# A decoder layer on one core: where the next batch's transposes and compression stand in a turn

## The chip, the cores and the metric

The kernel runs on one core of a Trainium2 chip. The core's engines work side by side, each through its own instruction queue in order: TensorE (PE in the profile; PEld is its weight load), VectorE (DVE), ScalarE (ACT), GpSimd (POOL) and the DMA queue SyncE (SP). They wait for one another through semaphores alone. The metric is the device time of one execution in microseconds (us), the median of three runs.

## The reference

One pre-norm decoder layer over 4 batches of 512 rows of 512 values: x plus latent attention of the normalised x, plus a gated state-space scan of a context, plus an MLP whose weights are rounded to MXFP4.

```python
cq = t5_norm(xn @ w_dq) * gamma_q; q = cq @ w_uq            # 16 heads, 96 plain + 32 rotated
ckv_kr = xn @ w_dkv; ckv = t5_norm(ckv_kr[..., :128])       # 4 key groups, 64 plain + 64 rotated
x1 = x + softmax(causal(q @ k.T / sqrt(128))) @ v @ w_o
u = silu(conv4(ctx @ in_proj.T)); dt = softplus(dt_proj(x_proj(u)))
state_t = state_t-1 * exp(dt_t * A) + dt_t * u_t * B_t       # 16 states, scanned over 512 steps
x2 = x1 + (sum_n C_n * state_n + D * u) * silu(norm(x1))
out = x2 + gelu(norm(x2) @ q4(up) + b) @ q4(down) + b
```

## The kernel before

`decoder_kernel` does attention and scan of all batches, `mlp` the rest. Each batch is one `turn`: a loop that is written out over n from FIRST = -4 to LAST = 47. Steps 0 to 31 are the attention units: unit n belongs to key group g = n // 8 and to query tile qt = n % 8 // 2, works on two heads, and has (qt + 1) * 128 keys, so units 24 to 29 run from 128 to 384 keys. In a step each engine emits its part for several units in flight: TensorE the scores of unit n (`score`), the spread of the inverse sums (`spread_inverse`), the values of n-4 and n-3 (`values`), the transposes of the probabilities of n-2 (`transpose_probs`); VectorE the row maximum of n (`row_max`, L1094); ScalarE the exponentials of n (`exps`, L842) and the evacuation of the transposes of n-2 (`probs_evac`). The scan's 16 states are spread over n = -2 to 33 by STEP_AT: VectorE alternates `feed` (L1118) and `scan` (L1126), ScalarE gives the decays (L854), GpSimd multiplies each scanned state by its C row (L1346) and adds it to y by an accumulating DMA (L1354).

Steps 32 to 47 end the turn: `half_tile` (L709) multiplies by w_o in eight halves of output tiles at the steps in HALVES, VectorE's `add_attention` (L1058) adds them to the stream and takes row statistics. In the same steps `next_batch` starts batch i+1 on every engine: the context projection (32, 33), the transposes of the normalised stream (`stream_transposed`, L658, step 34), the compression by w_dq and w_dkv (`compress`, L670, 35 and 36), whose result ScalarE copies into `comp`; the convolution of four taps (first tap ScalarE L930, the others VectorE L1151), tanh and `silu` that give u; `x_proj` (L680, 39), `split_bc`, `dt_proj` (40, 41); `compressed_norm` (L1216 on, step 40), its power on GpSimd, the normalisation of `comp` (L947, ScalarE, 44), its transposes (L730, 44) and copies; the softplus (L1181 to L1196) and the step widths du (L1201, 47). The stream of batch i+1 gets its statistics (`stream_stats`, L1048) at NORM_AT = 24 and is normalised on ScalarE at NORM_AT + 4 (`stream_norm`, L890). The prologue runs `next_batch` for batch 0 over 32 to 47 alone.

Steps -4 to -1 are the front of a turn: ScalarE's first decays, its gate of the previous batch (`gate`: normalise L890, tanh L903), the key copies (into `k_sb`), the v copy, `take_u` (y = D * u), the nope copies; TensorE's rope, key, v and nope projections (`project_rope`, L753, L759, L560); VectorE's row moments, `feed` and `scan` of state 0, `rotate` (L1086 to L1089), `gate` (L1069, L1072) and `second_zeros` (L1207, waits for `take_u`).

Two lists set who waits for whom on PSUM: `sc_uses` gives the order of uses of the four banks SC, in two halves, and `sc_free` waits for the evacuation of the use before in the same half; `tr_uses` and `tr_free` do so for the two banks TR.

```python
sc_half = [k % 2 for k in range(len(sc_uses))]                                    # L401
act.wait_ge(*av_done(i, UNITS))                                                   # L926, ahead of the first tap
```

Of the kernel before, what the change touches and what calls it, by code (L numbers as in the profile page):

```python
# [12 lines left out]
B, S, D = 4, 512, 512  # L13
# [21 lines left out]
HALVES = [UNITS + k for k in (5, 6, 10, 11, 12, 13, 14, 15)]  # L35
WO_TILES = ((0,), (1, 2), (3,))
NORM_AT = UNITS - 8
# [132 lines left out]
def decoder_kernel(nc, x, ctxT, w_in, w_uq_nope, w_uq_rope, w_uq_swap, w_ukv, w_o, vectors,  # L170
# [15 lines left out]
    with both, outer:  # L186
# [12 lines left out]
        with mem:  # L199
# [56 lines left out]
            comp = probs[:, :, :, :].rearrange("p k e s -> p (k e s)")[:, 0:NT * (2 * CQ + KR)].rearrange("p (t c) -> p t c", t=NT)  # L256
# [161 lines left out]

            def free(eng, i, uses, at):

                sig, count, turns = uses[at][2]
                eng.wait_ge(*sig(i, count, turns if at >= 0 else turns - 1))

            def sc_free(eng, i, kind, n):
                at = sc_place[kind, n]
                free(eng, i, sc_uses, next(k for k in range(at - 1, at - len(sc_uses), -1) if sc_half[k] == sc_half[at]))
# [22 lines left out]
            tr_uses += [("xt", c, (xt_evac, c + 1, 1)) for c in range(ND)]  # L449
# [6 lines left out]
            def tr_free(eng, i, kind, n):  # L456
                at = tr_place[kind, n]
                free(eng, i, tr_uses, at - 2 if at >= 2 else max(k for k in range(len(tr_uses)) if k % 2 == at) - len(tr_uses))
# [4 lines left out]
            def _(sp):  # L463
# [28 lines left out]
                def next_loads(b, after):  # L492
# [4 lines left out]
                    sp.wait_ge(*xt_done(b, ND))  # L497
# [46 lines left out]
            def _(pe):  # L544
# [105 lines left out]
                def stream_transposed(i, b):  # L650

                    pe.wait_ge(*xn_ready(b, 1))
                    if not in_turn(i):
                        pe.wait_ge(w_loaded[0], NW[0])
                    for c in range(ND):
# [18 lines left out]
                def x_proj(i, b):  # L674

                    pe.wait_ge(*u_ready(b, 1))
                    sc_free(pe, i, "xp", 0)
# [36 lines left out]
                def next_batch(i, n, b):  # L714
                    if n in (UNITS, UNITS + 1):
                        context_proj(i, b, n - UNITS)
                    if n == UNITS + 2:
                        stream_transposed(i, b)
                    if n in (UNITS + 3, UNITS + 4):
                        compress(i, b, n - UNITS - 3)  # L720
# [4 lines left out]
                    if n == UNITS + 12:  # L725
# [71 lines left out]
                for n in range(UNITS, LAST + 1):  # L797
                    if n == UNITS + 3:
                        pe.wait_ge(w_loaded[1], NW[1])
                    next_batch(-1, n, 0)  # L800
# [15 lines left out]
            def _(act):  # L816
# [96 lines left out]
                def next_batch(i, n, b):  # L913
# [5 lines left out]
                    if n == UNITS + 2:  # L919
                        for c in range(ND):  # L920
# [21 lines left out]
                    if n == UNITS + 12:  # L942
# [25 lines left out]
                    if n == UNITS + 14:  # L968
                        act.wait_ge(*ct_done(b, 1))
                        copy(cqT[:, :], tr_bank("ct", 0), gq).then_inc(ct_evac.sem, 1)  # L970
                        act.wait_ge(*ct_done(b, 2))
                        copy(ckvT[:, :], tr_bank("ct", 1), gkv).then_inc(ct_evac.sem, 1)

                def front(i, n, first):
# [49 lines left out]
                for n in range(UNITS, LAST + 1):  # L1024
# [11 lines left out]
            def _(dve):  # L1036
# [196 lines left out]
                def next_batch(i, n, b):  # L1233
                    if n == UNITS + 3:
# [5 lines left out]
                    if n == UNITS + 8:  # L1240
# [508 lines left out]
```

## Time and profile before

| what | us |
|---|---|
| median of three runs (lowest, highest) | 1302.49 (1301.92, 1302.6) |
| the profiled execution | 1303.87 |
| its span, first to last instruction | 1302.1 |
| prologue, to the first maximum of turn 0 | 89.70 |
| first maxima of turns 1, 2, 3 | 316.98, 548.74, 780.00 |
| MLP part, from about | 1009 |
| busy: PE, DVE, ACT, POOL | 1024.8, 1008.7, 710.1, 472.9 |

A row of a timeline gives the start, the duration, engine, line of the kernel and operation, output and input by the program's names with partitions x elements, how many instructions were merged, and in brackets how long the engine stood idle before it and what ended that. PE counts each fp32 matmul twice, as it is issued in two halves. Turns 0, 1 and 2 have the same pattern; the rows below are of turn 1 and of the seam behind it.

### The profile page before, as it was taken

The page shows a single profiled execution, that of the slowest core. Times are in us where ns is not written, and L with a number is a line of the kernel's source. Part 1 is how long each engine was busy: PE and PEld are TensorE (multiplying, and loading weights), DVE is VectorE, ACT ScalarE, POOL GpSimd, SP SyncE. Part 2 cuts the span into 40 slices and gives each one's busy share as a digit, 9 for nine tenths or more (in the row PEclk, how much of TensorE's full clock was granted, in tenths as well). Part 3 has the DMA queues.
Part 4 walks back from the last instruction along what each step waited for, and adds up shares of the span by engine and source line. Part 5 has one row for each costly group of instructions (what it writes and reads, how often), then busy time and mean ns, then how long its engine had stood idle before and what let it go on. Part 6 is the DMA issues. An engine that isn't in the chain of part 4 may idle for free. (4 is left out here: it accounts for less than half of the span.)

```text
span 1302.1 us, 16070 instructions
## 1 busy us (share of the span) xinstructions
PE 1024.8 (79%) x5405; PEld 576.6 (44%) x5426; DVE 1008.7 (77%) x1006; ACT 710.1 (55%) x1435; POOL 472.9 (36%) x187
## 2 busy tenths in 40 slices
PE   5468897995888799688878968888932378999997
PEld 3235554543554554345555435555412133444443
DVE  2669899577989968798996779999896799534434
ACT  3567677455767745666775566777203134444342
POOL 0115555212555531244554124556563245101010
PEclk9679998987899998788999988999965589999999
DMA  9026666502756560276666016666700600202020
GB/s 310 3 64 129 130 146 137 123 10 56 193 124 138 129 147 8 51 177 131 145 130 159 30 45 173 135 147 141 202 0 32 238 1 1 97 1 97 0 97 32
DMA packets 44584, 133.76 MB, mean 103 GB/s; under 512 B 7440, under 2 KB 8208, under 8 KB 35296
## 3 DMA queue, kind: packets, MB, share of 16 engines
q0 software_dynamic: 9216, 67.11, 26.5%
q1 hardware_dynamic: 25952, 48.80, 11.0%
q10 hardware_dynamic: 9344, 16.91, 3.9%
q8 instruction: 42, 0.69, 0.2%
q14 instruction: 30, 0.25, 0.1%
HBM read 52.98 MB, written 8.52 MB: 47 GB/s over the span
## 5 line engine op out<-in xcount | busy, mean ns | idle before, releaser
L1346 POOL TENSOR_TENSOR ring<-ring,c_sb 128x2048 f32<-128x2048 f32 x44 | 199.3, 4530 | 186.1 <-DVE ring L1126 186.1
L574 PE MATMUL SC<-k_sb,queries 128*128 128x512 f32 (+3 forms) x512 | 193.7, 489 | 62.6 <-ACT probs L842 39.4
L1126 DVE TENSOR_TENSOR_SCAN ring<-dA,ring 128x2048 f32<-128x2048 f32 x44 | 198.0, 4500 | 0.5 <-ACT dA L854 0.2
L854 ACT ACTIVATE dA<-dt,A 128x511 f32<-128x511 f32 x256 | 169.8, 722 | 18.5 <-DVE dA L1202 18.5
L842 ACT ACTIVATE probs<-SC,nmax 128x128 f32<-128x128 f32 (+3 forms) x256 | 132.8, 529 | 57.6 <-DVE nmax L1094 57.3
L574 PEld LDWEIGHTS SC<-k_sb,queries 128*128 128x128 f32 x512 | 84.6, 206 | 123.9 <-ACT probs L842 68.0
L818 ACT ACTIVATE probsT<-TR 128x512 f32<-128x512 f32 (+1 forms) x192 | 95.9, 527 | 72.0 <-PE TR L589 71.3
L1550 DVE SCALAR_TENSOR_TENSOR hlo<-hid,hscale,hhi 128x512 f16<-128x512 f32 x64 | 66.2, 1041 | 86.2 <-ACT hhi L1609 86.2
L1094 DVE TENSOR_REDUCE nmax<-SC 128x2 f32<-128x256 f32 (+3 forms) x128 | 103.5, 811 | 32.5 <-PE SC L576 32.3
L1346 POOL TENSOR_TENSOR padded<-padded,c_sb 128x2048 f32<-128x2048 f32 x20 | 90.9, 4546 | 101.3 <-DVE padded L1126 101.3
L709 PE MATMUL SC<-wo_sb,heads_out 128*128 128x512 f32 x256 | 121.7, 633 | 4.4 <-DVE xs L1058 4.4
L589 PE MATMUL TR<-ident,probs 128*128 128x128 f32 x640 | 101.2, 286 | 22.2 <-ACT rT_shift L818 17.6
L1607 ACT ACTIVATE hid<-fUP,upb 128x512 f32<-128x512 f32 x64 | 43.9, 687 | 110.0 <-PE fUP L1647 109.9
L1118 DVE TENSOR_TENSOR ring<-du,BC 128x2048 f32<-128x2048 f32 x44 | 99.8, 2269 | 0.2
L614 PE MATMUL AV<-probsT,v_sb 128*64 128x128 f32 x1280 | 87.8, 286 | 13.9 <-DVE heads_out L1108 13.8
L589 PEld LDWEIGHTS TR<-ident,probs 128*128 128x128 f32 x640 | 72.5, 144 | 48.9 <-ACT rT_shift L818 21.5
L1126 DVE TENSOR_TENSOR_SCAN padded<-dA,padded 128x2048 f32<-128x2048 f32 x20 | 91.5, 4575 | 0.0
L1337 POOL TENSOR_TENSOR rstd<-veps,mhalf 128x4 f32<-128x4 f32 (+1 forms) x12 | 17.0, 1421 | 199.7 <-DVE veps L77 199.7
L614 PEld LDWEIGHTS AV<-probsT,v_sb 128*64 128x64 f32 x1280 | 75.4, 143 | 20.8 <-issue 20.7
L709 PEld LDWEIGHTS SC<-wo_sb,heads_out 128*128 128x128 f32 x256 | 51.2, 204 | 69.7 <-issue 61.8
L1647 PE MATMUL fUP<-zhi,queries 128*128 128x512 f16 x256 | 66.6, 383 | 4.9 <-DVE zlo L1544 4.5
L1660 PE MATMUL fDN<-down_weights,hhi 128*128 128x512 bf16 x242 | 64.9, 386 | 2.8 <-DVE hlo L1550 1.1
(196 smaller groups left out, 1857.8 us busy)
## 6 DMA issues: line engine op xcount, KB each, us to landing
y<-ring POOLq DMA_DIRECT2D x44, 1024.0 KB, 7.9
y<-padded POOLq DMA_DIRECT2D x20, 1024.0 KB, 8.4
c_sb<-c_scratch ACTq DMA_DIRECT2D x64, 256.0 KB, 3.8
xn<-in_x SPq DMA_DIRECT2D x5, 1024.0 KB, 8.4
zn<-x_scratch SPq DMA_DIRECT2D x5, 1024.0 KB, 7.0
xs<-in_x SPq DMA_DIRECT2D x4, 1024.0 KB, 12.9
queries<-rot SPq DMA_DIRECT2D x64, 64.0 KB, 2.0
x_scratch<-xs SPq DMA_DIRECT2D x4, 1024.0 KB, 4.4
```

The costliest lines, as they stand in the source:

```text
L574: mm(o[:, e, 0:keys], q_sb[:, g % 2, 2 * a + e, qt * P:(qt + 1) * P], k_sb[:, g, 0:keys], start=True, stop=False)
L589: last = tr(tr_bank("pt", m)[:, at * P:(at + 1) * P], probs[:, n % 2, e, kt * P:(kt + 1) * P], ident[:, :])
L614: last = mm(AV[VD * e:VD * (e + 1), at:at + P], v_sb[:, kt, VD * g:VD * (g + 1)], probsT[:, n % 2, e * (qt + 1) + kt, :], start=kt == 0, s ...
L709: last = mm(wo_slot(k, last_turn)[:, at, :], heads_out[:, j, t * P:(t + 1) * P], wo_sb[:, j, :], start=j == 0, stop=j == PAIRS - 1)
L818: return nc.scalar.activation(o, src, ACT.Copy, scale=scale)
L842: last = nc.scalar.activation(probs[:, n % 2, e, 0:keys], sc_slot("score", n)[:, e, 0:keys], ACT.Exp, bias=nmax[:, n % 2, e:e + 1], accum_ ...
L854: last = nc.scalar.activation(dA[s % 2][:, m, 1:S], dt[:, m, 1:S], ACT.Exp, scale=A[:, m, s:s + 1])
L1094: V.tensor_reduce(nmax[:, n % 2, :], sc_slot("score", n)[:, :, 0:keys], AX.X, ALU.max, negate=True)\
L1118: V.tensor_tensor(by_rows(ring[s % 3]), du[:, :, :], BC[:, :].unsqueeze(1).broadcast_to([P, NI, S]), ALU.mult)\
L1126: V.tensor_tensor_scan(r, dA[s % 2][:, :, :].rearrange("p m l -> p (m l)"), r, 0.0, ALU.mult, ALU.add)\
L1346: G.tensor_tensor(by_rows(ring[s % 3]), by_rows(ring[s % 3]), c_sb[:, s % 2, :].unsqueeze(1).broadcast_to([P, NI, S]), ALU.mult).then_inc( ...
L1647: last = mm(UP[:, n % 2, :], up[:, c, n * P:(n + 1) * P], z[:, c, :], start=h + c == 0, stop=h == 1 and c == ND - 1)
```

## The change

The statistics of the next stream move from step 24 to 16 and its normalisation to step 20. Its transposes are made in two pairs at steps 24 and 26 and the compression in two halves at 27 and 29, each in the SC half that the next unit's score takes, which then waits for ScalarE's copy; all other uses alternate as before. `comp` lies in the first 320 columns of each row of xn, no longer in probs, so the next load of xn waits for its last readers. In a turn the compressed statistics move to step 34, the normalisation of comp to 36, its transposes and copies to 37. The half tiles of w_o move to steps 35 to 38, 43, 44, 46 and 47, in groups of 2, 1 and 1 tiles. On VectorE rotation 0 goes ahead of feed 0 and the gate ahead of scan 0; on ScalarE `take_u` goes behind the nope copies. The prologue follows the list PROLOGUE.

```diff
--- before.py
+++ after.py
@@ -32,9 +32,11 @@
-HALVES = [UNITS + k for k in (5, 6, 10, 11, 12, 13, 14, 15)]
-WO_TILES = ((0,), (1, 2), (3,))
-NORM_AT = UNITS - 8
+HALVES = [UNITS + k for k in (3, 4, 5, 6, 11, 12, 14, 15)]
+WO_TILES = ((0, 1), (2,), (3,))
+NORM_AT = UNITS - 16
+XT_AT, IN_AT = (UNITS - 8, UNITS - 6), (UNITS - 5, UNITS - 3)
+PROLOGUE = (UNITS, UNITS + 1) + XT_AT + IN_AT + tuple(range(UNITS + 2, LAST + 1))
@@ -253,7 +255,7 @@
-            comp = probs[:, :, :, :].rearrange("p k e s -> p (k e s)")[:, 0:NT * (2 * CQ + KR)].rearrange("p (t c) -> p t c", t=NT)
+            comp = xn[:, :, 0:2 * CQ + KR]
@@ -398,9 +400,12 @@
                     sc_uses.append(q_uses(g + 1)[k // 2])
-            sc_half = [k % 2 for k in range(len(sc_uses))]
+                if n in IN_AT:
+                    sc_uses.append(("in", IN_AT.index(n), (in_evac, IN_AT.index(n) + 1, 1)))
+            ins = [k for k, use in enumerate(sc_uses) if use[0] == "in"]
+            sc_half = [(k - sum(at <= k for at in ins)) % 2 if k not in ins else (k - sum(at < k for at in ins)) % 2
+                       for k in range(len(sc_uses))]
             for use, half in ((("inp", 0, (inp_evac, 1, 1)), 0), (("inp", 1, (inp_evac, 2, 1)), 1),
-                              (("in", 0, (in_evac, 1, 1)), 0), (("in", 1, (in_evac, 2, 1)), 1),
@@ -416,14 +421,20 @@
+            def earlier(i, uses, half, at):
+
+                k = at - 1
+                while half(k) != half(at) or k >= 0 and isinstance(i, int) and i == B - 1 and uses[k][2][2] == 1:
+                    k -= 1
+                return k
@@ -446,7 +457,9 @@
-            tr_uses += [("xt", c, (xt_evac, c + 1, 1)) for c in range(ND)]
+                if n + 2 in XT_AT:
+                    h = XT_AT.index(n + 2)
+                    tr_uses += [("xt", c, (xt_evac, c + 1, 1)) for c in (2 * h, 2 * h + 1)]
@@ -494,7 +507,9 @@
                     sp.dma_start(ctxb[:, :, :], ctx_t[after]).then_inc(ctx_loaded.sem, 16)
-                    sp.wait_ge(*xt_done(b, ND))
+                    sp.wait_ge(*krot_ready(b, 1))
+                    sp.sem_inc(issued, 1)
+                    sp.wait_ge(*ct_done(b, 2))
                     sp.sem_inc(issued, 1)
                     sp.dma_start(xn[:, :, :], x_t[after]).then_inc(xn_loaded.sem, 16)
@@ -714,15 +734,18 @@
-                    if n == UNITS + 2:
-                        stream_transposed(i, b)
-                    if n in (UNITS + 3, UNITS + 4):
-                        compress(i, b, n - UNITS - 3)
+                    if n in XT_AT:
+                        stream_transposed(i, b, XT_AT.index(n))
+                    if n in IN_AT:
+                        if not in_turn(i):
+                            pe.wait_ge(w_loaded[1], NW[1])
+                            pe.wait_ge(*(in_evac(b, 1) if IN_AT.index(n) else inp_evac(b, 2)))
+                        compress(i, b, IN_AT.index(n))
...
-                    if n == UNITS + 12:
+                    if n == (UNITS + 5 if in_turn(i) else UNITS + 12):
                         pe.wait_ge(*comp_ready(b, 1))
@@ -930,16 +951,21 @@
-                    if n in (UNITS + 3, UNITS + 4):
-                        k = n - UNITS - 3
+                    if n in IN_AT:
+                        k = IN_AT.index(n)
                         act.wait_ge(*in_done(b, k + 1))
                         copy(comp[:, 2 * k:2 * k + 2, :], sc_slot("in", k)[:, :, 0:2 * CQ + KR]).then_inc(in_evac.sem, 1)
+                    if n == (UNITS + 5 if in_turn(i) else UNITS + 14):
+                        act.wait_ge(*ct_done(b, 1))
+                        copy(cqT[:, :], tr_bank("ct", 0), gq).then_inc(ct_evac.sem, 1)
+                        act.wait_ge(*ct_done(b, 2))
+                        copy(ckvT[:, :], tr_bank("ct", 1), gkv).then_inc(ct_evac.sem, 1)
...
-                    if n == UNITS + 12:
+                    if n == (UNITS + 4 if in_turn(i) else UNITS + 10):
                         act.wait_ge(*cn_rstd(b, 2))
@@ -991,9 +1012,9 @@
                     if n == FIRST + 3:
-                        take_u(i)
                         nope(i, 0)
                         nope(i, 1)
+                        take_u(i)
@@ -1231,14 +1252,14 @@
                 def next_batch(i, n, b):
+                    if n == (UNITS + 2 if in_turn(i) else UNITS + 8):
+                        compressed_norm(i, b)
...
-                    if n == UNITS + 8:
-                        compressed_norm(i, b)
@@ -1282,14 +1303,15 @@
+                        if n == FIRST + 1:
+                            rotate(i, 0)
+                        if n == FIRST + 3 and not first:
+                            gate(i)
                         if s >= 0 and scanning:
                             scan(i, s)
                         elif s >= 0:
                             feed(i, s)
                         if n == FIRST + 3:
-                            rotate(i, 0)
-                            if not first:
-                                gate(i)
                             second_zeros(i)
```

## Rows read from the trace of the kernel before

**Rows 1.** Windows of two stretches: us, busy us per engine (instructions), granted clock, DMA share, GB/s.
```profile
427.00:461.50 34.50, 25.96 (x189) 16.82 (x188) 34.40 (x35) 26.00 (x65) 20.86 (x9) 0.90 0.63 136
...
462.00:549.00 87.00, 73.08 (x237) 37.66 (x236) 59.35 (x72) 45.37 (x65) 17.08 (x11) 0.90 0.24 57
```

**Rows 2.** Timeline of VectorE, seam between turns 1 and 2: start, us, engine line operation, [idle before].
```profile
477.74 8.29 DVE L1151 SCALAR_TENSOR_TENSOR probsT<-padded,cw,probsT 128x512 f32<-128x512 f32 x12 [5.33 <-ACT probsT L930]
...
501.01 2.28 DVE L1181 SCALAR_TENSOR_TENSOR ring<-dt 128x2048 f32<-128x2048 f32 x1
...
516.22 2.29 DVE L1201 TENSOR_TENSOR du<-dt,dA 128x2048 f32<-128x2048 f32 x1
...
524.15 0.69 DVE L1058 TENSOR_TENSOR xs<-SC,xs 128x512 f32<-128x512 f32 x1 [3.17 <-PE SC L709]
```

**Rows 3.** Timeline of TensorE, same seam.
```profile
469.93 1.92 PE L614 MATMUL AV<-probsT,v_sb 128*64 128x128 f32 x32
...
471.78 1.09 PE L658 MATMUL TR<-ident,xn 128*128 128x128 f32 x8
...
475.03 8.88 PE L670 MATMUL SC<-w_in_sb,queries 128*128 128x320 f32 x32 [0.76 <-ACT queries L818]
...
483.74 7.03 PE L709 MATMUL SC<-wo_sb,heads_out 128*128 128x512 f32 x16
```

**Rows 4.** Timeline of VectorE, front of turn 2.
```profile
528.89 4.42 DVE L1126 TENSOR_TENSOR_SCAN ring<-dA,ring 128x2048 f32<-128x2048 f32 x1
...
533.23 0.67 DVE L1086 TENSOR_TENSOR SC<-SC,cosq 128x512 f32<-128x512 f32 x1
...
535.13 5.00 DVE L1069 SCALAR_TENSOR_TENSOR heads_out<-heads_out 128x2048 f32<-128x2048 f32 x1
...
548.74 0.42 DVE L1094 TENSOR_REDUCE nmax<-SC 128x2 f32<-128x256 f32 x1 [3.32 <-PE SC L576]
```

**Rows 5.** Timeline of VectorE, units 24 to 28 of turn 1.
```profile
427.07 2.44 DVE L1048 BATCH_NORM_STATS2 st<-xn 128x6 f32<-128x512 f32 x4
...
429.54 1.84 DVE L69 TENSOR_TENSOR mtmp<-st 128x4 f32<-128x4 f32 x1
...
442.97 0.95 DVE L1094 TENSOR_REDUCE nmax<-SC 128x2 f32<-128x768 f32 x1
```

**Rows 6.** Timeline of ScalarE, units 25 to 36 of turn 1.
```profile
427.79 1.32 ACT L854 ACTIVATE dA<-dt,A 128x511 f32<-128x511 f32 x2
...
429.01 1.07 ACT L818 ACTIVATE probsT<-TR 128x512 f32<-128x512 f32 x2
...
445.08 2.92 ACT L890 ACTIVATE xn<-xn,rT_shift,rstd 128x512 f32<-128x512 f32 x4
...
479.63 0.70 ACT L818 ACTIVATE probs<-SC 128x640 f32<-128x640 f32 x1 [1.92 <-PE SC L670]
```

**Rows 7.** Timeline of TensorE, units 22 to 26 of turn 1.
```profile
414.29 1.12 PE L574 MATMUL SC<-k_sb,queries 128*128 128x512 f32 x2 [0.95 <-ACT probs L842]
...
432.57 3.14 PE L614 MATMUL AV<-probsT,v_sb 128*64 128x128 f32 x32 [2.26 <-DVE heads_out L1108]
```

**Rows 8.** Timeline of ScalarE, front of turn 2.
```profile
527.86 2.93 ACT L890 ACTIVATE heads_out<-xs,rT_shift,rstd 128x512 f32<-128x512 f32 x4 [4.68 <-POOL rT_shift L1339]
...
532.64 2.38 ACT L818 ACTIVATE k_sb<-SC 64x512 f32<-64x512 f32 x4
```

**Rows 9.** Timeline of GpSimd, front of turn 2.
```profile
533.48 4.50 POOL L1346 TENSOR_TENSOR ring<-ring,c_sb 128x2048 f32<-128x2048 f32 x1 [5.66 <-DVE ring L1126]
```

**Rows 10.** Timeline of ScalarE, prologue.
```profile
24.78 2.91 ACT L930 ACTIVATE probsT<-padded,hcb,cw 128x512 f32<-128x512 f32 x4
...
33.87 0.70 ACT L818 ACTIVATE probs<-SC 128x640 f32<-128x640 f32 x1 [3.60 <-PE SC L670]
...
56.85 3.17 ACT L947 ACTIVATE probs<-probs,rT_shift,rstd 128x128 f32<-128x128 f32 x8
```

**Rows 11.** Timeline of VectorE, first maximum of turn 0.
```profile
89.70 0.42 DVE L1094 TENSOR_REDUCE nmax<-SC 128x2 f32<-128x256 f32 x1 [2.90 <-PE SC L576]
```

More of the change, by code:

```diff
@@ L424, in sc_free @@
             def sc_free(eng, i, kind, n):
-                at = sc_place[kind, n]
-                free(eng, i, sc_uses, next(k for k in range(at - 1, at - len(sc_uses), -1) if sc_half[k] == sc_half[at]))
+                free(eng, i, sc_uses, earlier(i, sc_uses, lambda k: sc_half[k], sc_place[kind, n]))
             def unit(n):
@@ L457, in tr_free @@
                 at = tr_place[kind, n]
-                free(eng, i, tr_uses, at - 2 if at >= 2 else max(k for k in range(len(tr_uses)) if k % 2 == at) - len(tr_uses))
+                free(eng, i, tr_uses, earlier(i, tr_uses, lambda k: k % len(tr_uses) % 2, at))
             block = outer.enter_context(nc.Block())
@@ L648, in context_proj, with stream_transposed @@
                     last.then_inc(inp_done.sem, 1)
[L650 to L655, printed above, removed]
+                def stream_transposed(i, b, h):
+                    if h == 0:
+                        pe.wait_ge(*xn_ready(b, 1))
+                        if not in_turn(i):
+                            pe.wait_ge(w_loaded[0], NW[0])
+                    elif not in_turn(i):
+                        pe.wait_ge(*xt_evac(b, 2))
+                    for c in (2 * h, 2 * h + 1):
                         tr_free(pe, i, "xt", c)
@@ L676, in x_proj @@
                     pe.wait_ge(*u_ready(b, 1))
+                    if not in_turn(i):
+                        pe.wait_ge(*in_evac(b, 2))
                     sc_free(pe, i, "xp", 0)
@@ L716, in next_batch @@
                         context_proj(i, b, n - UNITS)
-                    if n == UNITS + 2:
-                        stream_transposed(i, b)
-                    if n in (UNITS + 3, UNITS + 4):
-                        compress(i, b, n - UNITS - 3)
+                    if n in XT_AT:
+                        stream_transposed(i, b, XT_AT.index(n))
+                    if n in IN_AT:
+                        if not in_turn(i):
+                            pe.wait_ge(w_loaded[1], NW[1])
+                            pe.wait_ge(*(in_evac(b, 1) if IN_AT.index(n) else inp_evac(b, 2)))
+                        compress(i, b, IN_AT.index(n))
                     if n == UNITS + 7:
@@ L795, in turn @@
                             half_tile(i, HALVES.index(n), last_turn)
-                for n in range(UNITS, LAST + 1):
-                    if n == UNITS + 3:
-                        pe.wait_ge(w_loaded[1], NW[1])
+                for n in PROLOGUE:
                     next_batch(-1, n, 0)
@@ L918, in next_batch @@
                         copy(padded[:, 2 * k:2 * k + 2, TAPS - 1:], sc_slot("inp", k)).then_inc(inp_evac.sem, 1)
-                    if n == UNITS + 2:
-                        for c in range(ND):
+                    if n in XT_AT:
+                        for c in (2 * XT_AT.index(n), 2 * XT_AT.index(n) + 1):
                             act.wait_ge(*xt_done(b, c + 1))
@@ L967, in next_batch @@
                         nc.scalar.activation(logp[:, :, :], onep[:, :, :], ACT.Ln).then_inc(logp_ready.sem, 1)
[L968 to L972, printed above, removed]
                 def front(i, n, first):
@@ L1023, in _ @@
                 stream_norm(0)
-                for n in range(UNITS, LAST + 1):
+                for n in PROLOGUE:
                     next_batch(-1, n, 0)
@@ L1309, in _ @@
                 stream_stats(0)
-                for n in range(UNITS, LAST + 1):
-                    if n == UNITS + 6:
+                for n in PROLOGUE:
+                    if n == UNITS + 7:
                         dve.wait_ge(w_loaded[1], NW[1])
```

## The prediction

> All times are microseconds. A "unit" is one pass of the turn's hand-written step number n; a "seam" is the stretch from unit 32 of one turn to unit 0 of the next, of which there are three; the prologue does the seam's work for batch 0 alone.
>
> **What bounds it now.** I read the stages by windows first. In the last units of a turn, 427.0 to 461.5, VectorE is busy 34.40 of 34.50 while TensorE is busy 25.96; in the seam, 462 to 549, TensorE is busy 73.08 of 87 and VectorE only 59.35 [rows 1]. So units go at VectorE's pace and TensorE has 8.5 idle there, while the seam goes at TensorE's pace and VectorE has 27.7 idle. The other two seams look the same. The change moves TensorE work from the second place to the first.
>
> Then the timelines of the seam. On VectorE the convolution waits 5.33 for ScalarE's first tap, and the last attention tile waits 3.17 for TensorE [rows 2]. TensorE runs without a break: two transposes (1.09 each pair), compression (8.88), the first output tile (7.03), and so on [rows 3]. The front of the next turn is a chain: scan, rotation, gate, a wait for ScalarE's y copies, a wait of 3.32 for the first score; unit 0 starts at 548.74, 30.2 behind the step widths, which end at 518.5 [rows 2, 4].
>
> **The change, part by part, per turn with a next batch (three of them).**
>
> (a) Row statistics move from unit 24 to 16. At 24 they take 4.9 of VectorE, of which 1.84 is one small operation that ends when GpSimd's product of step 11 ends, where its kind takes 0.2 [rows 5]. At unit 16 that product is over, so 3.2. VectorE is the bound at both: -1.7.
>
> (b) ScalarE's normalisation of the stream, 2.92 [rows 6], moves from unit 28 to 20. At 28 it hid: VectorE had no wait behind it. At 20 the score of unit 22 waits for unit 21's exponentials even now [rows 7], and these stand behind it in ScalarE's queue. Ends: 0 (hidden again) and 2.92. The scores of 22 and 23 have 1.1 and 0.1 to spare before VectorE asks for them, and the loss is carried on from the first to the second, so I take 2.75, near the upper end.
>
> (c) Transposes and compression in units 24 to 29. TensorE gets 1.09 twice and 4.44 twice, 11.1; ends: 2.6 (8.5 of idle swallow the rest) and 11.1. The chain decides, since the score of unit 28 now needs the compressed tiles copied out of its buffer. From the exponentials of unit 24 at 427.1: those of 24, 25 and 26 (0.7, 0.7, 0.9), two decays of 1.25, the four stream copies and one pair of evacuations (three times 1.07), two small copies (0.75), all in ScalarE's order, 8.8; a transposition on TensorE 0.4, a compression 4.4, its copy 0.7, the score 1.5: 15.8 in all [rows 3, 6]. VectorE reaches the maximum of unit 28 at 442.97, 15.9 after 427.07 [rows 5]; without the statistics that is 11.0, and small waits on the way for the scores of 25 and 26 and the exponentials of 25 make it 12.4: it waits 3.4. At unit 30 the same chain, shorter by the two transposes, leaves 2.5. Sum 1.4 + 3.4 + 2.5 = 7.3, and TensorE, which sets when the taps may start, comes out 0.4 behind that: +7.7.
>
> (d) The seam's first half. With transposes and compression gone, ScalarE's taps start when the last values end, 2.9 earlier. The chain taps, convolution (8.29), tanh, gate of u is then later than TensorE's four half tiles and the new context transposes (14 + 1.0), so x_proj comes only 3.1 earlier, not 11: the chain of VectorE and ScalarE is late next. The compressed statistics move from between split and softplus to behind the last scan, where VectorE idles for the last values and then 5.33 for the tap [rows 2]; if that cover were gone, their 3.9 would push the convolution. TensorE gets a wait for the comp normalisation ahead of the third half tile, with two half tiles and x_proj behind it; GpSimd can give its power only after the last product, so up to 1 may be lost there, which the later u chain covers. Ahead of the softplus, which starts at 501.01, that takes out 0.4, and the comp normalisation leaves ScalarE's queue between exp and log: 0.4. Sum -3.9; ends -0.7 and -5.
>
> (e) The front. Tiles 2 and 3 are done before VectorE asks, so after the step widths: two additions and statistics 2.85, moments 0.9, GpSimd's power 1.4, ScalarE's stream normalisation 2.93 and tanh 1.9 to 10.1 [rows 8]. Rotation (2.0) and feed lie beside these. Then the gate, 2 operations of 2.29, scan 4.42: 19.1; and 0.8 because the y copies now stand behind the nope copies on ScalarE. Unit 0 at 19.9 in place of 30.2, with keys, queries and score ready by then (the key copies, 2.38, end at 12.5): -10.3; ends -3.3 (only the score's wait) and -12. The gate's first operation is the choice here: it takes 5.00 now, starting at 535.13, but GpSimd's product ends at 537.98 and 2.15 later so does the gate [rows 4, 9]; a VectorE operation of that size takes 2.29 elsewhere [rows 2]. With the scan behind the gate GpSimd has no product to run, so 2.29.
> The Trainium skill (SBUF — State Buffer, section "Who interferes with whom") says that a VectorE instruction with two SBUF inputs and a GpSimd one that reads SBUF exclude each other, the later waiting out the earlier. By that rule it is 2.29; by the row's bare 5.00 each seam gives 2.7 less, 8.1 in all.
>
> Sum per turn: -1.7 + 2.75 + 7.7 - 3.9 - 10.3 = -5.45; three turns -16.4.
>
> (f) Prologue. ScalarE's queue now has both copies of the compressed tiles before the first tap: the tap moves from 24.78 to behind the second copy, which ends at 34.57 now [rows 10] and 0.8 later then, as both compressions share one buffer there: +10.6. The comp normalisation (3.17) comes ahead of the exp instead of behind it: +3.2, less 0.4 of a wait that goes. Rotation ahead of the scan lets the v projection start 6.9 earlier, but key copies, nope copies and then the y copies follow on ScalarE; of the 19.5 from step widths to unit 0 at 89.70 [rows 11] about 15.6 stay: -3.9. Sum +9.5; ends +6 and +13.5.
>
> (g) Priced at nothing: the last turn's half tiles and additions (same work; the double tile comes before the single one; TensorE waits there), the load of xn behind krot and the context transposes on SP's queue (it has half a turn, and what follows on SP waits for the next rotation, far later), the padding memset and power on GpSimd's queue (idle there).
>
> Total -16.4 + 9.5 = -6.9. The profiled execution took 1303.87 and becomes 1297.0; the median of the three runs is 1302.49, 1.4 lower: **1295.6, I say 1296.**
>
> **Rivals.**
> *A, the insertion hides.* TensorE's 8.5 of idle swallow half of (c) and ScalarE's slack all of (b): per turn 2.6 + 2.75 less, 16 in all: 1280. For it: 34.5 of window with so much idle. Against: the chain of (c) goes through ScalarE and the score buffer, not through TensorE's load. 0.18.
> *B, slower: compression at the lower clock.* It ran at 8.88 in the dense seam. In the units TensorE works between waits: behind one of 2.26 the values of two units took 3.14, where those of the dense seam took 1.92, and the window's granted clock is 0.90 [rows 1, 3, 7]. At 1.2 in place of 2.4 GHz both halves cost 8.9 more per turn, 26.6 in all: 1322. It decides from 2.3 per turn on, a quarter of the compression at the lower level. Against: by (c) the gaps before the compressions are under 1. 0.10.
> The Trainium skill (TensorE: Matmul & The Clock Gate, section "HAM oscillation — how this bites in real kernels") warns that matmul bursts with waits between them fall to the lower clock. By that rule the time is B's.
> *C, the front gives little.* The gate stands ahead of the first scan, so a late tanh now holds scan, y and unit 0. If unit 0 gains only 5.5 instead of 10.3, the total is +7.5: 1310. Decides from 2.3 per seam on. 0.12.
> *D, the gate stays at 5.00.* 1304, no change. 0.10.
>
> **Numbers.** Forecast case 0.50 (1290 to 1301). About 0.2%, 2.6, is what a measurement of this kernel can tell from no change. Faster by more: 0.44 of the forecast case and all of A, 0.62. Within: 0.06 of the forecast case, D's 0.08, C's 0.04, 0.18. Slower: B, most of C, the rest of D, 0.20. The range 1284 to 1307 takes in the near part of A, D, and C down to a gain of 6.5; beyond are the far part of A, B and the rest of C, 0.2.
>
> **What would show it.** Right: VectorE's maximum waits for TensorE's score by 3 and 2.5 at units 28 and 30 in the first three turns and not in the last; (b) as a wait of 1 to 2 before the maximum of 22; x_proj 15.7 behind the last values in place of 18.9 [rows 3]; the gate 2.29; no wait of 3.3 before unit 0; the first tap at 35; unit 0 of turn 0 near 99. Wrong: compressions over 5 per half, no waits at 28 and 30, a scan 0 later than 20 behind the step widths, or a prologue shift under 6.

## The result and the profile after

The changed kernel takes 1299.22 us (median of 8 runs, 1294.54 to 1302.52) where the kernel before took 1302.62 (8 runs): a ratio of 0.9966, 95% interval 0.9956 to 0.9976, 3.1 to 5.7 us faster. The profiled execution took 1302.52, the slowest of its eight, with a span of 1300.7; against the profiled execution of before the traces account for 1.4, not for the 3.4 of the medians. A likely place for the other 2 is the clock in the prologue (experiment 4).

First the windows of the changed kernel: units 24 to 31 of turn 1, and the seam behind them (columns as in [rows 1]).

```profile
442.90:479.50 36.60, 33.49 (x245) 23.23 (x244) 29.71 (x26) 26.66 (x68) 19.71 (x7) 1.00 0.55 116
479.50:554.00 74.50, 63.05 (x205) 29.59 (x203) 59.53 (x74) 40.63 (x57) 13.51 (x10) 0.93 0.24 61
```

The work went where it was meant to go: TensorE is now busy 33.49 of 36.60 in these units and VectorE 29.71; before, VectorE had no idle time there [rows 1]. From the maximum of unit 31 to that of unit 0 the seam takes 77.8, before 90.7.

VectorE in units 22 to 31 of turn 1 (timeline; the bracket is the idle time and what ended it):

```profile
432.81 1.23 DVE L1115 TENSOR_REDUCE nmax<-SC 128x2 f32<-128x1024 f32 x1 [2.92 <-PE SC L591]
437.46 1.23 DVE L1115 TENSOR_REDUCE nmax<-SC 128x2 f32<-128x1024 f32 x1 [0.83 <-PE SC L591]
...
444.35 0.42 DVE L1115 TENSOR_REDUCE nmax<-SC 128x2 f32<-128x256 f32 x1 [0.63 <-PE SC L591]
...
459.24 0.96 DVE L1115 TENSOR_REDUCE nmax<-SC 128x2 f32<-128x768 f32 x1 [3.56 <-PE SC L591]
...
470.22 1.23 DVE L1115 TENSOR_REDUCE nmax<-SC 128x2 f32<-128x1024 f32 x1 [2.26 <-PE SC L591]
```

The first two are the price of the normalisation at unit 20, the last two that of the compression: the maxima of units 28 and 30 wait for the score that wants the compression's buffer. Before, the maximum of unit 28 had no wait [rows 5].

TensorE at the same place and in the seam, and the same score of unit 14 as a measure:

```profile
389.41 1.12 PE L589 MATMUL SC<-k_sb,queries 128*128 128x512 f32 x2 [2.44 <-ACT probs L863]
...
429.00 1.75 PE L589 MATMUL SC<-k_sb,queries 128*128 128x512 f32 x2 [3.67 <-ACT probs L863]
...
430.65 2.02 PE L589 MATMUL SC<-k_sb,queries 128*128 128x512 f32 x2
...
452.12 4.56 PE L688 MATMUL SC<-w_in_sb,queries 128*128 128x320 f32 x16
457.47 0.91 PE L589 MATMUL SC<-k_sb,queries 128*128 128x384 f32 x2 [0.79 <-ACT xn L839]
...
505.51 3.69 PE L700 MATMUL SC<-dA,xp_sb 128*112 128x512 f32 x8 [0.88 <-DVE dA L1179]
```

A half of the compression takes 4.56, half of the 8.88 of the dense seam [rows 3]. The score of unit 22 (429.00, 430.65) takes 1.75 and 2.02 for its two heads, behind a wait of 3.67, where the first head of unit 14 takes 1.12, behind a wait of 2.44. x_proj waits for u, 0.88, and starts 15.7 behind the last values of the turn, which end at 489.83.

The front of turn 2 on VectorE, from the step widths on:

```profile
529.69 2.29 DVE L1222 TENSOR_TENSOR du<-dt,dA 128x2048 f32<-128x2048 f32 x1
...
541.83 2.29 DVE L1090 SCALAR_TENSOR_TENSOR heads_out<-heads_out 128x2048 f32<-128x2048 f32 x1 [2.06 <-ACT heads_out L924]
...
546.47 4.42 DVE L1147 TENSOR_TENSOR_SCAN ring<-dA,ring 128x2048 f32<-128x2048 f32 x1
553.77 0.06 DVE L1228 MEMSET dA<- 128x4 f32 x1 [2.89 <-ACT y L839]
553.85 0.42 DVE L1115 TENSOR_REDUCE nmax<-SC 128x2 f32<-128x256 f32 x1
```

The gate's first operation takes 2.29 in place of 5.00, the wait of 3.32 for the first score is gone [rows 4], and unit 0 comes 21.87 behind the step widths in place of 30.23. In its place stands a wait of 2.89 for the y copies. ScalarE shows why:

```profile
547.91 1.02 ACT L839 ACTIVATE queries<-SC 96x1024 f32<-96x1024 f32 x1 [2.77 <-PE SC L575]
550.17 1.02 ACT L839 ACTIVATE queries<-SC 96x1024 f32<-96x1024 f32 x1 [1.24 <-PE SC L575]
...
551.09 2.55 ACT L839 ACTIVATE y<-dA,vec_sb 128x512 f32<-128x512 f32 x4
```

The y copies (2.55) start behind the second query copy, though ScalarE had idled 2.77 ahead of the first.

The prologue, ScalarE, against [rows 10]:

```profile
35.21 0.70 ACT L839 ACTIVATE xn<-SC 128x640 f32<-128x640 f32 x1 [4.68 <-PE SC L688]
35.81 2.91 ACT L951 ACTIVATE probsT<-padded,hcb,cw 128x512 f32<-128x512 f32 x4
...
67.60 3.18 ACT L973 ACTIVATE xn<-xn,rT_shift,rstd 128x128 f32<-128x128 f32 x8 [2.42 <-POOL rT_shift L1361]
70.69 1.90 ACT L990 ACTIVATE ring<-ring 128x2048 f32<-128x2048 f32 x1
```

The taps follow the second copy of the compressed tiles, 11.0 later than before; the normalisation stands ahead of exp, and VectorE waits 5.1 for exp where it waited 2.0. Unit 0 of turn 0 comes at 102.70 in place of 89.70 [rows 11].

From the starts of VectorE's maxima in the two traces: the prologue loses 13.0, turn 0 with its seam gains 1.4, turn 1 6.5, turn 2 6.0, the rest 0.5; 1.4 in all. So the change gains some 14 in its three turns and pays nearly all of it back once, in the prologue.

### The profile page after: what moved, and what is told of

Its sections match the earlier page's. It is cut to its first block and busy times, and to the rows that moved or that the text cites. A ratio compares the mean times of both kernels' runs of the same rounds, so it can differ in the third digit from the quotient of the medians.

```text
span 1300.7 us, 16098 instructions
## 1 busy us (share of the span) xinstructions
PE 1016.2 (78%) x5426; PEld 561.7 (43%) x5426; DVE 1004.1 (77%) x1006; ACT 711.2 (55%) x1435; POOL 479.2 (37%) x187
## 5 line engine op out<-in xcount | busy, mean ns | idle before, releaser
L589 PE MATMUL SC<-k_sb,queries 128*128 128x512 f32 (+3 forms) x512 | 186.5, 474 | 67.3 <-ACT probs L863 50.4
L589 PEld LDWEIGHTS SC<-k_sb,queries 128*128 128x128 f32 x512 | 79.9, 195 | 127.7 <-ACT probs L863 77.4
L1368 POOL TENSOR_TENSOR padded<-padded,c_sb 128x2048 f32<-128x2048 f32 x20 | 90.7, 4537 | 83.4 <-DVE padded L1147 83.4
L629 PE MATMUL AV<-probsT,v_sb 128*64 128x128 f32 x1280 | 84.9, 280 | 2.0 <-DVE heads_out L1129 2.0
L575 PE MATMUL SC<-cqT,nope_sb 128*96 128x512 f32 x128 | 73.3, 708 | 16.4 <-ACT k_sb L839 15.6
```

Source lines behind the costliest of these rows:

```text
L589: mm(o[:, e, 0:keys], q_sb[:, g % 2, 2 * a + e, qt * P:(qt + 1) * P], k_sb[:, g, 0:keys], start=True, stop=False)
L629: last = mm(AV[VD * e:VD * (e + 1), at:at + P], v_sb[:, kt, VD * g:VD * (g + 1)], probsT[:, n % 2, e * (qt + 1) + kt, :], start=kt == 0, s ...
L1368: G.tensor_tensor(by_rows(ring[s % 3]), by_rows(ring[s % 3]), c_sb[:, s % 2, :].unsqueeze(1).broadcast_to([P, NI, S]), ALU.mult).then_inc( ...
```

## The experiments

All runs are compared with the kernel before on the same chip; the time of the changed kernel is its 1299.22. The kernel before took 1302.62 to 1304.45 in these sets of runs, so a difference to the 1299.22 is uncertain by 1 to 2. A single execution of one kernel differs by up to 8 us from the next (1294.54 to 1302.52 above), so verdicts rest on medians of 4 to 6 runs and on the waits in the traces.

**1. The prologue alone mended.** ScalarE's list for the prologue has the taps ahead of both compressions, and the normalisation is behind exp again.

```diff
-                for n in PROLOGUE:
+                for n in PROLOGUE[:4] + (UNITS + 3,) + tuple(n for n in PROLOGUE[4:] if n != UNITS + 3):
...
-                    if n == (UNITS + 4 if in_turn(i) else UNITS + 10):
+                    if n == (UNITS + 4 if in_turn(i) else UNITS + 12):
```

> The changed kernel with ScalarE's first taps of the prologue ahead of both copies of the compressed tiles, and the normalisation of comp between exp and log again. Theory 1 (the later first tap and the normalisation ahead of exp make up the prologue's loss): the first tap back at about 25 in place of 35.8, no wait of 5.1 behind the softplus's first operation, first maximum of turn 0 at 88 to 90 in place of 102.7, time about 13 to 14 less than the changed kernel, 1285 to 1287. Theory 2 (TensorE's compressions, or the copies left behind the tap, hold x_proj in their turn): first maximum at 95 or later, time 1291 or more.

1285.82 (4 runs), ratio 0.9864 (0.9844 to 0.9884): 13.4 below the changed kernel. ScalarE and VectorE in the prologue of this kernel:

```profile
23.72 2.92 ACT L951 ACTIVATE probsT<-padded,hcb,cw 128x512 f32<-128x512 f32 x4
28.67 0.70 ACT L839 ACTIVATE xn<-SC 128x640 f32<-128x640 f32 x1 [2.03 <-PE SC L688]
```

```profile
57.39 1.23 DVE L1206 TENSOR_SCALAR ring<-ring 128x2048 f32<-128x2048 f32 x1 [1.98 <-ACT ring L990]
...
85.17 0.42 DVE L1115 TENSOR_REDUCE nmax<-SC 128x2 f32<-128x256 f32 x1
```

Theory 1: the first tap is back at 23.7, the wait at 2.0, unit 0 at 85.2. The prologue's loss was the queue order on ScalarE: unit 0 now stands 0.8 ahead of where the front's order alone puts it (85.98 in the kernel of experiment 5). The run undoes both moves at once; what each cost is read from the traces, in (f) below.

**2. take_u ahead of the nope copies again.**

```diff
-                        nope(i, 0)
-                        nope(i, 1)
                         take_u(i)
+                        nope(i, 0)
+                        nope(i, 1)
```

> The changed kernel with take_u ahead of the nope copies again, as before. Theory 1 (the y copies, 2.55, fit into ScalarE's idle time ahead of the first query copy, and now stand between the last query copy and the first maximum): the first maximum comes 1.5 to 2 earlier in each seam and in the prologue, 6 to 8 in all, 1291 to 1293. Theory 2 (my 0.8 per seam): 3 in all, 1296. Theory 3 (take_u waits for the gate's product and pushes both query copies): nothing, or later by up to 1.3 per seam.

1295.52 (6 runs), ratio 0.9944 (0.9926 to 0.9962): 3.7 less, with intervals that overlap a little. The time is that of theory 2, but the trace shows why only in part as it has it: the gain of theory 1 is there at the front, and most of it is lost again in the units. Unit 0 comes 20.1 behind the step widths in place of 21.9, so the place of take_u is worth 1.8 per seam. But the maximum of unit 14 now waits 2.83 in turn 1, where it waited 1.32 in the changed kernel. TensorE and VectorE there:

```profile
383.33 2.08 PE L589 MATMUL SC<-k_sb,queries 128*128 128x512 f32 x2 [2.45 <-ACT probs L863]
```

```profile
387.03 1.23 DVE L1115 TENSOR_REDUCE nmax<-SC 128x2 f32<-128x1024 f32 x1 [2.83 <-PE SC L591]
```

The wait ahead of the score is the same, 2.45 and 2.44; what differs is the score, 2.08 against 1.12: it ran at the lower of the two clock levels (granted 0.50 from 383 to 385 in the windows of this kernel, 1.00 in the changed kernel at the same unit). Units 0 to 15 of turns 1 and 2 take 71.6 and 72.0 in place of 70.0.

**3. The front's old order in the changed kernel.** The three moves of the front undone.

```diff
-                        if n == FIRST + 1:
-                            rotate(i, 0)
-                        if n == FIRST + 3 and not first:
-                            gate(i)
...
                         if n == FIRST + 3:
+                            rotate(i, 0)
+                            if not first:
+                                gate(i)
                             second_zeros(i)
...
+                        take_u(i)
                         nope(i, 0)
                         nope(i, 1)
-                        take_u(i)
```

> The changed kernel with the front's order of before: feed and scan 0, then rotation and gate, take_u ahead of the nope copies. Theory 1 (the order is what gains in the front): first maxima of turns 1 to 3 come 4 to 6 later behind the step widths than in the changed kernel (21.9), that of turn 0 by 2, time 14 to 18 more, 1313 to 1317; the gate's first operation takes 4 to 5 beside GpSimd's product. Theory 2 (what gains is that the output tiles are added before, so that no wait for TensorE is left): 0 to 2 per seam, 1299 to 1305, and the gate takes 2.29 with the product running beside it.

1319.19 (4 runs), ratio 1.0125 (1.0103 to 1.0146). VectorE, then GpSimd, at the front of turn 2:

```profile
550.53 5.01 DVE L1090 SCALAR_TENSOR_TENSOR heads_out<-heads_out 128x2048 f32<-128x2048 f32 x1
...
564.14 0.42 DVE L1115 TENSOR_REDUCE nmax<-SC 128x2 f32<-128x256 f32 x1 [3.32 <-PE SC L591]
```

```profile
548.88 4.51 POOL L1367 TENSOR_TENSOR ring<-ring,c_sb 128x2048 f32<-128x2048 f32 x1 [5.66 <-DVE ring L1147]
```

Unit 0 comes 25.84 behind the step widths in each seam, 4.0 later than in the changed kernel: theory 1. The gate is back at 5.01 beside the product of GpSimd, which ends at 553.39, 2.15 before the gate's operation does. The 20 above the changed kernel are more than the 14 to 18 of theory 1, and the units again make the difference: units 0 to 15 of turns 1 and 2 take 72.2 and 72.7 in place of 70.0. Without the front's order the change is slower than before by 16, and nearly all of that is the prologue: unit 0 of turn 0 comes at 104.09, 14.4 later than before, while turns 0 to 2 with their seams take 228.8, 231.2 and 231.7, before 227.3, 231.8 and 231.3.

**4. The normalisation one tile per unit.** The diff shows the call alone; `stream_norm` and `normalise` take the list of tiles.

```diff
...
-                            if n == NORM_AT + 4:
-                                stream_norm(i + 1)
+                            if NORM_AT + 4 <= n < NORM_AT + 4 + NT:
+                                stream_norm(i + 1, (n - NORM_AT - 4,))
```

> The changed kernel with the stream normalisation (2.92, four activations) spread as one tile each over units 20 to 23. Theory 1 (at unit 20 the whole 2.92 stands ahead of exponentials that the next score waits for; 0.73 at a time fits in): the waits of 2.95 and 0.8 before the maxima of units 22 and 23 go, 2.5 to 3.5 less in each of three turns, 1289 to 1292. Theory 2 (ScalarE has no room in any of these units, so that four small delays add up to the same): within 1 per turn of the changed kernel, 1296 to 1299.

1286.96 (4 runs), ratio 0.9882 (0.9861 to 0.9904): 12.3 less. The maxima of units 22 and 23 wait for nothing:

```profile
420.78 1.19 DVE L1117 TENSOR_REDUCE nmax<-SC 128x2 f32<-128x1024 f32 x1
...
424.69 1.22 DVE L1117 TENSOR_REDUCE nmax<-SC 128x2 f32<-128x1024 f32 x1
...
432.48 0.42 DVE L1117 TENSOR_REDUCE nmax<-SC 128x2 f32<-128x256 f32 x1 [1.53 <-PE SC L591]
```

Theory 1, 3.3 per turn (units 0 to 31 take 144.2 in place of 147.5), after 0.9 given back at unit 25. Three times 3.3 is 9.9 of the 12.3; where the rest comes from stays open. The run also gives a second look at the same prologue: unit 0 of turn 0 at 98.71 in place of 102.70, 14.47 behind the step widths in place of 17.28. The granted clock of that stretch is 0.88 here and 0.70 in the profiled execution of the changed kernel, whose code there is the same. In the trace of experiment 6 unit 0 of turn 0 comes at 99.29. So the profiled execution of the changed kernel probably lost there what the median has; as only this one execution was profiled, it is not shown.

**5. The front's order alone, on the kernel before.**

```diff
+                        if n == FIRST + 1:
+                            rotate(i, 0)
+                        if n == FIRST + 3 and not first:
+                            gate(i)
...
                         if n == FIRST + 3:
-                            rotate(i, 0)
-                            if not first:
-                                gate(i)
                             second_zeros(i)
...
-                        take_u(i)
                         nope(i, 0)
                         nope(i, 1)
+                        take_u(i)
```

> The kernel before with nothing of the change but the front's new order (rotation 0 ahead of feed 0, gate ahead of scan 0, take_u behind the nope copies). Theory 1 (the order alone gives what the front gave, and the moved compression is not needed for it): unit 0 comes 4 earlier behind the step widths in each seam and about 5 in the prologue, the gate takes 2.29, 15 to 19 less than the kernel before, a ratio of 0.985 to 0.988, faster than the whole change. Theory 2 (without the moved compression the last output tile comes too late, so that the gate now holds the first scan): 0 to 2 per seam and 5 in the prologue, a ratio of 0.991 to 0.996.

1283.72 (5 runs), ratio 0.9847 (0.9834 to 0.9859). The front of turn 2 on VectorE:

```profile
506.31 2.29 DVE L1201 TENSOR_TENSOR du<-dt,dA 128x2048 f32<-128x2048 f32 x1
...
514.14 0.69 DVE L1058 TENSOR_TENSOR xs<-SC,xs 128x512 f32<-128x512 f32 x1 [3.07 <-PE SC L709]
...
522.76 2.29 DVE L1069 SCALAR_TENSOR_TENSOR heads_out<-heads_out 128x2048 f32<-128x2048 f32 x1 [2.06 <-ACT heads_out L903]
...
534.08 0.43 DVE L1094 TENSOR_REDUCE nmax<-SC 128x2 f32<-128x256 f32 x1
```

Theory 1: the late tile (3.07) is still there, yet unit 0 comes 25.5 behind the step widths in place of 30.2. Three moved calls alone gain 20 by the ratio, against 4.4 for the whole change. Of the 20.7 between the two profiled executions 3.7 lie ahead of turn 0 and 13.4 in the three seams, the 15 to 19 of theory 1; the other 3.6 lie in the units of turns 1 and 2. With experiment 3 the two parts add up, all by their ratios: order -20.0, moved compression +16.3, together -3.7, and the change measures -4.4.

**6. The compression in quarters**, one row tile at each of units 27 to 30; compression, copies and their signals count four in place of two.

```diff
-XT_AT, IN_AT = (UNITS - 8, UNITS - 6), (UNITS - 5, UNITS - 3)
+XT_AT, IN_AT = (UNITS - 8, UNITS - 6), (UNITS - 5, UNITS - 4, UNITS - 3, UNITS - 2)
```

> The changed kernel with the compression in four quarters of one row tile each, at units 27 to 30, in place of two halves at 27 and 29. Theory 1 (the waits of 3.56 and 2.26 at units 28 and 30 are the chain compression, copy, score behind the exponentials; a quarter shortens it by 2.2 of TensorE and 0.3 of ScalarE): waits of about 1.2 at most at units 28 to 31, 3.5 to 5 less per turn, 1285 to 1289, and the prologue's first tap about 1 earlier. Theory 2 (TensorE's work of 8.9 has no room in these units at all): four waits of about 1.4 in place of two, 1297 to 1300. Theory 3 (two more waits for copies on ScalarE cost more than the shorter chain gives): above 1301.

1297.81 (6 runs), ratio 0.9953 (0.9936 to 0.9971), which cannot be told from the changed kernel. The maxima of units 28 to 31:

```profile
452.45 0.96 DVE L1113 TENSOR_REDUCE nmax<-SC 128x2 f32<-128x768 f32 x1 [1.14 <-PE SC L591]
...
458.46 0.96 DVE L1113 TENSOR_REDUCE nmax<-SC 128x2 f32<-128x768 f32 x1 [0.35 <-PE SC L591]
...
463.96 1.22 DVE L1113 TENSOR_REDUCE nmax<-SC 128x2 f32<-128x1024 f32 x1 [2.34 <-PE SC L591]
...
471.06 1.22 DVE L1113 TENSOR_REDUCE nmax<-SC 128x2 f32<-128x1024 f32 x1 [1.17 <-PE SC L591]
```

Four waits of 5.0 in all in place of two of 5.8: theory 2. With the chain shortened, TensorE itself is late: from 450.68 to 468.87 it has no gap but the 0.53 ahead of each score.

**7 and 8. The edits together**: 1, 2 and 4, and then with the quarters as well.

> The changed kernel with the three edits together: taps of the prologue ahead of the copies, stream normalisation one tile per unit, take_u ahead of the nope copies. If they add: 13.4 + 12.2 + 3.7 less than 1299.2, so 1268 to 1272. If take_u's gain at the front (1.8 per seam) is no longer given back by slower scores in the units, 1265 to 1267. If the first two overlap, 1275 or more.

> The three edits and the compression in quarters. If all add: 10 to 14 below the kernel with the three edits, 1256 to 1260. If the quarters give nothing: the same as that kernel.

1272.90 (5 runs), ratio 0.9761 (0.9748 to 0.9774), and 1273.90 (5 runs), 0.9772 (0.9759 to 0.9784). The gains of experiments 1 and 4, 13.4 and 12.3, would come to 1273.5 by themselves, so take_u's place gives nothing beside them; unit 14 waits 2.9 in all four turns. The first and the fourth edit without take_u's were not run together. The kernel of run 7 has the lowest median: 2.4% below before, 2.0% below the change. Experiments 8, 10 and 12 cannot be told from it.

**9. The best without the moved compression**: the kernel before with rotation and gate moved, take_u left where it was.

> The kernel before with rotation 0 ahead of feed 0 and gate ahead of scan 0 alone; take_u stays ahead of the nope copies. It stands for the best that was found without moving the compression. Theory 1 (take_u's place is worth 1.8 per seam and 1 in the prologue at the front, and part of it is given back by slower scores in the units): 3 to 6 less than with take_u behind, 1278 to 1281. Theory 2 (all is given back): 1283 to 1285. In either case above the 1272.9 of the changed kernel with its three edits, which tells that the moved compression gains only where its prologue and its normalisation are mended.

1283.02 (5 runs), ratio 0.9838 (0.9824 to 0.9851), no different from experiment 5: theory 2. The trace shows the same exchange as experiment 2: unit 0 comes 24.2 to 24.6 behind the step widths in place of 25.4 to 25.5, and units 0 to 15 of turns 1 and 2 take 72.5 and 72.3 in place of 70.6. Against the 1272.9 of run 7, the moved compression is worth 10 once its prologue and its normalisation are mended, and costs 16 before that.

**10 and 11. TensorE kept at work in its waits**: products of the identity into a free bank TR, in the kernel of run 7 and in that of experiment 9.

```diff
+                def fill(i, kind, k, count):
+                    tr_free(pe, i, kind, k)
+                    for _ in range(count):
+                        mm(tr_bank(kind, k)[:, 0:P], ident[:, :], ident[:, :], start=True, stop=True)
...
+                        if n == FIRST + 3:
+                            fill(i, "yt", 0, 12)
                         front(i, n, first)
+                        if n in (6, 14, 22):
+                            fill(i, "inv", n // 2 - 2, 6)
```

> The changed kernel with the three edits, and TensorE kept at work in four of its waits of a turn: 6 products of the identity by itself into a free bank TR ahead of the scores of units 6, 14 and 22, and 12 ahead of the nope projections of the front. Theory 1 (the score of unit 14 takes 2.08 where it takes 1.12 elsewhere because the granted clock falls in the wait of 2.45 ahead of it; so do the nope projections behind their wait of 4.51): the score back at 1.1, the wait of VectorE at unit 14 at 1.3 in place of 2.9, the nope projections at 4 or less, 1.6 less in each of four turns and up to 1 at each front, 1263 to 1268. Theory 2 (the clock follows something else, or the added work itself delays the scores): the same or slower, 1272 to 1278.

> The kernel before with the two moves of the front and the same added products on TensorE. If the dips of the clock cost what they show (units 7 and 14 of the kernel before): 3 to 8 less than without the products. If not: within 2 of it.

1273.86 (5 runs), 0.9764 (0.9748 to 0.9780): no gain; and 1279.63 (5 runs), 0.9818 (0.9800 to 0.9835), 3.4 less, with intervals that overlap: unclear. TensorE of the first, unit 14 of turn 1, the seam and the front of turn 2, then VectorE of the same turn 1:

```profile
361.37 1.50 PE L792 MATMUL TR<-ident 128*128 128x128 f32 x12
363.98 1.12 PE L589 MATMUL SC<-k_sb,queries 128*128 128x512 f32 x2 [1.11 <-ACT probs L872]
...
481.19 5.28 PE L711 MATMUL SC<-low,dtw_sb 16*128 16x512 f32 x8 [0.76 <-ACT low L848]
...
516.98 3.67 PE L575 MATMUL SC<-cqT,nope_sb 128*96 128x512 f32 x8 [1.84 <-ACT k_sb L848]
```

```profile
334.44 1.23 DVE L1126 TENSOR_REDUCE nmax<-SC 128x2 f32<-128x1024 f32 x1 [2.17 <-PE SC L591]
...
366.17 1.22 DVE L1126 TENSOR_REDUCE nmax<-SC 128x2 f32<-128x1024 f32 x1 [1.31 <-PE SC L591]
```

What theory 1 said of the filled places is there: the score 1.12, the nope projections 3.67 (5.37 in run 7), unit 14's wait 1.31. But the lower level now lies elsewhere. Unit 7 of turn 1 waits 2.17 where it waited 1.46, and its own score takes 1.02 and 1.08 in both kernels: TensorE comes late to it, with a mean granted clock of 0.82 from unit 1 to unit 5, in run 7 0.91. More is lost in the seams behind turns 1 and 2, which take 78.0 and 78.7 in place of 76.0; in the first of them `dt_proj` (481.19) takes 5.28 where it takes 3.69 in run 7. So filling these places does not pay in the kernel of run 7.

**12. The spread normalisation two units earlier**, at 18 to 21, on the kernel of run 7.

> The changed kernel with the three edits, the four tiles of the stream normalisation at units 18 to 21 in place of 20 to 23. Theory 1 (the wait of 1.53 at unit 25 that the spread normalisation left is its last tile in unit 23, ahead of the transposes of unit 24): the wait falls to 0.6, 0.9 less in each of three turns, 1269 to 1272. Theory 2 (it waits for TensorE's transposes in any case, or units 18 and 19 have no room): the same or slower, 1272 to 1275.

1273.22 (5 runs), ratio 0.9764 (0.9751 to 0.9777). VectorE in turn 1, units 7 and 25:

```profile
337.52 1.22 DVE L1117 TENSOR_REDUCE nmax<-SC 128x2 f32<-128x1024 f32 x1 [2.05 <-PE SC L591]
...
419.77 0.42 DVE L1117 TENSOR_REDUCE nmax<-SC 128x2 f32<-128x256 f32 x1 [0.63 <-PE SC L591]
```

The wait at unit 25 fell to 0.63 as theory 1 has it, and unit 7's rose from 1.46 to 2.05, again with a mean granted clock of 0.82 in place of 0.91 from unit 1 to unit 5: the total did not move.

## Where the prediction held and where it missed, step by step

The direction and the range held. The gain was predicted as 6.9 and is 3.4 by the medians (4.4 by the ratio): several terms were mis-sized, and one effect was not in the sum. Luck had a part in the direction: between the two profiled executions the terms (a) to (e) gain 8.9 in three turns, where 16.4 were predicted, (f) costs 13.0, and 5.0 come from the effect that was not in the sum.

(a) Predicted -1.7. Unit 16 takes 3.2 longer, and unit 24 has 4.9 less to do (4.25 in the starts of the maxima, where the new wait of 0.63 stands against it): -1.7.

(b) Predicted +2.75, measured +3.9 in turns 1 and 2 and +5.3 in turn 0. The maximum of unit 22 waits 2.92, where 1 to 2 was the sign. This step was mis-sized: it priced the 2.92 of ScalarE and not what the longer wait does to TensorE. The two heads of unit 22's score took 1.75 and 2.02 where 1.12 and 1.08 are the times of such a pair in unit 14: 1.6 more, at a granted clock of 0.57 in the window from 429 to 433. Experiment 4 gives 3.3 of it back per turn.

(c) Predicted +7.7 with waits of 3.4 and 2.5 at units 28 and 30; measured 3.56 and 2.26, and +6.6 in all by the starts of the maxima: 1.25 up to unit 27, 3.6 at unit 28, 2.3 at unit 30, and 0.6 regained at unit 29. The chain was read rightly, but the sentence that it and not TensorE's load decides was only half true: experiment 6 shortened it and found TensorE right behind.

(d) Predicted -3.9 with x_proj 15.7 behind the last values; measured 15.7 and -4.5 in turns 1 and 2, -3.5 in turn 0.

(e) Predicted -10.3, measured -8.2, -8.4 and -7.8. The gate is 2.29 and the score's wait is gone, as predicted; the term that failed is the 0.8 for the y copies behind the nope copies. They start only when the second query copy is done, and VectorE waits 2.89 for them behind the scan; experiment 2 gets 1.8 of it back at the front.

(f) Predicted +9.5; 13.0 in the profiled execution, 9.0 in the trace of experiment 4 with the same prologue, 9.6 in that of experiment 6, where the prologue differs by the quarters alone. The pieces were taps +11.0 (predicted +10.6) and 3.1 of exp (predicted +3.2); the front gives back 2.1 in the profiled execution, at a granted clock of 0.70, and 4.9 in experiment 4, at 0.88, where 3.9 were predicted.

Not in the sum: units 0 to 15 of turns 1 and 2 became 2.45 and 2.55 shorter. In turn 1 the maxima of units 7 and 14 wait 1.46 and 1.32 in place of 2.17 and 2.93, in turn 2 unit 7 gains 0.9 and unit 12 1.5. No work was moved into or out of these units; their mean granted clock is 0.98 in the changed kernel, 0.90 and 0.88 before. The traces tie it to the place of take_u. Where it stands behind the nope copies (the changed kernel, experiments 1, 4, 5 and 6), units 0 to 15 take 70.0 to 70.8 in turns 1 and 2; where it stands ahead of them (the kernel before, experiments 2, 3, 7, 8, 9 and 12) they take 71.6 to 72.7, but for 70.05 in one turn of experiment 8. The changed kernel and experiment 2, and experiments 5 and 9, differ in this place alone. So the move that (e) priced at a loss of 0.8 loses more than that at the front and gains most or all of it back in the units; how it acts on the clock there is not shown.

The rivals. A: the insertion did not hide. Its sum does not fit its condition either: with (c) at its lower end of 2.6 and (b) at nothing, 7.85 less per turn would give 1272, not 1280. B: the compression ran at full speed, 4.56 and 4.47 per half. The Trainium skill (TensorE: Matmul & The Clock Gate, section "HAM oscillation — how this bites in real kernels") warns of matmul bursts between waits; the trace agrees for scores behind waits of 2.4 to 3.7 (1.75 to 2.08 in place of 1.12), though not behind every one, and not for the compression. C: the scan behind the gate did start later, but unit 0 gained 8, not 5.5. D: the gate is 2.29 without a product beside it and 5.01 with one (experiment 3), so it is not the operation itself that was long.

What the prediction did not see is that a large part of its term (e) needs none of the rest. Experiment 5 shows that the order alone gives 4.1 to 4.7 of the 7.8 to 8.4 per seam, without the cost of (b), (c) and (f); experiment 3 shows that the earlier output tiles and what goes with them give 4.0 to 4.4 without the order.

## What to carry to other kernels

Take a change apart and run each part alone: here three moved calls gained 20, the large part cost 16, and the whole looked like a small gain. A step that is moved inside a steady loop is moved in the prologue too, where nothing covers it: look at each engine's queue there, and at what now stands ahead of the first long chain. A block of work put on an engine that feeds the bound goes in pieces no longer than the slack of one unit (2.92 at once cost 3.9, four times 0.73 cost 0.6).

## What was not expected of the hardware

TensorE's granted clock makes small gains unstable. The same score behind the same wait took 1.12 in one kernel (wait of 2.44) and 2.08 in another (2.45). Three edits that each took a wait away as meant (experiments 2, 10 and 12) found TensorE at the lower level somewhere else, where a maximum then waited 0.6 to 1.5 longer or a seam took 2.0 to 2.7 longer, and the total moved by less than was gained or not at all. Executions of one kernel go with it: 1294.54 at a mean granted clock of 0.922, 1302.52 at 0.914. What sets which stretch is slowed stays open: the place of take_u goes with it from turn to turn, but why one of two equal waits is followed by the lower level the runs do not show.
